# Two small loads at the head, and routing pieces in other steps, in a fused attention and mixture-of-experts kernel

## The chip, the cores and the metric

The kernel runs on one core of a Trainium2 chip. The metric is the device time of one execution in microseconds (us). TensorE (PE in the rows), VectorE (DVE), ScalarE (ACT), GpSimd (POOL) and SyncE (SP) run their own instruction lists and meet at semaphores; SyncE issues most of the DMAs.

## The reference

Four sequences (B = 4) of 1024 tokens with 256 features, 16 heads of 16, 8 experts with a hidden size of 512, two experts for each token. Cut to what matters:

```python
mod = (silu(c) @ wmod).reshape(4, 6, 1, -1)          # sa, ca, ga, sb, cb, gb
h = layernorm(x) * (1 + ca) + sa
x = x + ga * (causal_attention(h, wq, wk, wv) @ wo.T)
h = layernorm(x) * (1 + cb) + sb
xn = h * rsqrt(mean(h * h) + 1e-6) * norm_scale
top, idx = top_k(xn @ w_router.T, 2);  weights = softmax(top)
ffn = sum_k weights[k] * ((u * silu(gate)) @ w_down[idx[k]].T)   # u, gate = split(xn @ w_up[idx[k]].T)
x = x + gb * (ffn + h)
```

## The kernel before

`modulation` makes the columns of `mod`. `front` holds all of the attention and the routing; `experts` runs 71 tiles of 128 tokens through the weights of the expert that owns each, and adds the results to the output by indirect DMA.

`front` begins with nine steps (`steps`) over half sequences: normalise, project to queries and keys in three bf16 parts each, store the parts, project the values. SyncE then loads "stacks" of parts (`load_stacks`: 12 DMAs for one group of four heads). The row maxima of the first 62 score units are made in here too.

The attention loop has 16 groups (`GROUPS`; batch b, head group g) of 24 steps (`STEPS`; six units of keys and queries by four heads). A step c makes on TensorE two score units for the maxima of a later group (line 600; a ring of three PSUM banks, `in_ring`), the scores themselves (line 720), and in odd steps the products with the values (line 697, `weigh`). VectorE takes the maxima (lines 1115 and 1117), ScalarE the exponentials (line 799), GpSimd cuts the diagonal blocks (line 993). In step 18 the maxima are turned into rows (`turn`), which SyncE stores into the stacks for the next group (`store_maxima`); TensorE needs them in step 0 of that group.

The routing of a half sequence h (512 tokens; halves 0 to 5 in the loop, 6 and 7 behind it, `INSIDE` = 6) is spread over the same steps by hand. `first_step(h)` is step 14 of group 2h + 3, `rel` counts the steps from there, and each engine's `route_at` says what it does at which `rel`. So rel 10 to 33 is an even group and rel 34 to 57 the odd one after it. The pieces, in order: `take_recips` (one over the softmax sums, rel 3), `divide`, `project_out` ("op", two parts of the output projection on TensorE), `add_x`, `take_stats`, `aggregate`, `take_rstd` (GpSimd), `minus_mean`, `take_z` (ScalarE), `modulate`, `transpose_half` ("xt"), `take_squares`, `take_rrms` (GpSimd), `route_scores` ("sc"), `find_best`, `choose`, `ranks` ("rk"), `take_slots`, `positions`, `take_xn`, `take_ratio`, `columns`, `take_product` and `add_base`, then the scatter of the rows by GpSimd (rel 66 and on). "op", "xt", "sc" and "rk" take banks of the same ring of three as the maxima:

```python
OP_AT, XT_AT, SC_AT, RK_AT = (16, 18), (32, 34), 38, 42
def first_step(h):
    return STEPS * (2 * h + 3) + 14
```

Every engine works its list in order. On SyncE the body of a group (`body`, inside `front`) stores the outputs of a group (`store_out`), and in odd groups from the third on calls `begin_half(h)`, which before the change stores the base of the half before, loads the modulation's rows for a new batch, waits for the outputs to have landed, and loads the softmax sums, the outputs `ot_in` and `x`; then come `store_maxima` and `return_recips`. The `x` of halves 0 to 6 lies in one buffer (`x1`). The router's weights `wr` and the norm's `scol` are loaded behind `steps` and behind the stacks (lines 560 and 561); VectorE scales `wr` by `scol` (line 1449) ahead of the attention loop, and TensorE waits for that (`wr_ready`).

Of the kernel before, what the change touches and what calls it, by code (L numbers as in the profile page):

```python
# [29 lines left out]
KC = D // P  # L30
# [49 lines left out]
STEPS = NU * HPG  # L80
# [34 lines left out]
OP_AT, XT_AT, SC_AT, RK_AT = (16, 18), (32, 34), 38, 42  # L115
# [167 lines left out]
def front(nc, keep, dram, w, halved):  # L283


    with ExitStack() as ctx:
# [66 lines left out]
        x1 = lambda h: xr[h == INSIDE + 1]  # L353
# [46 lines left out]
        def _(sp):  # L400
# [65 lines left out]
            def load_x(h):  # L466

                b, u = divmod(h, 2)
                sp.dma_start(x1(h)[:], dram["x"][b, u * BLK:(u + 1) * BLK, :].rearrange("(n p) d -> p n d", p=P)).then_inc(rt["x_in"], 16)
# [18 lines left out]

# [40 lines left out]
            def body(b, g, nxt):  # L529
                i = G * b + g  # L530
                h = (i - 3) // 2 if i % 2 and i >= 3 else None
                if i == GROUPS - 1:
# [4 lines left out]
                    load_x(INSIDE + 1)  # L537
# [22 lines left out]
            sp.dma_start(wr[:], dram["wr"]).then_inc(rt["small_in"], 16)  # L560
            sp.dma_start(scol[:], dram["scale"]).then_inc(rt["small_in"], 16)
# [230 lines left out]
        def _(act):  # L792
# [120 lines left out]
            def route_at(i, c):  # L913

                for h, rel in halves_at(i, c):
                    if rel == 25 or rel == 26:
                        take_z(h, rel - 25)
                    if rel == XT_AT[0] or rel == XT_AT[1]:
                        take_transposed(h, rel // XT_AT[1])
                    if rel == 33 or rel == 35:  # L920
                        take_squares(h, rel // 35)
                    if rel == 44 or rel == 45:
                        take_xn(h, rel - 44)
                    if rel == 46:
# [61 lines left out]
        def _(pl):  # L986
# [59 lines left out]
            def route_at(i, c):  # L1046
# [4 lines left out]
                for h, rel in halves_at(i, c):  # L1051
                    if rel == 22:
                        take_rstd(h)
                    if rel == 42:
# [53 lines left out]
        def _(dve):  # L1108
# [285 lines left out]
            def route_at(i, c):  # L1394

                for h, rel in halves_at(i, c, INSIDE + 1):
# [4 lines left out]
                    if rel == 14 or rel == 15:  # L1401
                        divide(h, rel - 14)
# [451 lines left out]
```

## Time and profile before

| | us |
|---|---|
| three runs: lowest, median, highest | 1166.56, 1169.61, 1171.75 |
| the profiled execution's own time | 1165.66 |
| its span, first to last instruction | 1163.7 |
| busy TensorE, VectorE, ScalarE, GpSimd | 990.4, 780.8, 570.9, 434.7 |
| mean granted clock of TensorE, share of 2.4 GHz | 0.937 |
| head up to the first exponential of the attention | 176.7 |
| attention loop, up to its last product with the values | 176.7 to 719.3 |
| routing of the last two halves, up to the first expert's load | 719.3 to 789.1 |
| experts | 789.1 to the end |

A row of the timeline reads: start, duration, engine, line of the program, instruction, what it writes and reads, how often; in brackets the idle time of the engine before it and what ended that. "SPq" is SyncE issuing a DMA. A window row reads: stretch, its length, then for each engine its busy time and its number of instructions, and the granted clock, the DMA engines' busy share and their GB/s. Matmul ends are modelled, so TensorE's busy time is an upper bound of its work.

### The profile page before, as it was taken

How to read it: one execution, taken by the hardware profiler on the slowest of the kernel's cores; microseconds unless marked ns; L12 is line 12 of the kernel's file. 1: busy time of each engine (PE TensorE's matmuls, PEld its weight loads, DVE VectorE, ACT ScalarE, POOL GpSimd, SP SyncE). 2: the span in 40 equal slices, each digit the busy share in tenths (PEclk: the TensorE clock that was granted, in tenths of full speed). 3: DMA queues.
4: the chain of work that ended last, by engine and by line, in shares of the span. 5: the costliest groups of instructions: out<-in, count | busy, mean ns of one | idle time of the engine just before them, and what ended most of it. 6: DMA issues, size and time to landing. Idle time of an engine off the chain costs nothing. (4 is left out here: it accounts for less than half of the span.)

```text
span 1163.7 us, 20490 instructions
## 1 busy us (share of the span) xinstructions
PE 990.4 (85%) x5994; PEld 571.0 (49%) x5995; DVE 780.8 (67%) x2460; ACT 570.9 (49%) x938; POOL 434.7 (37%) x568
## 2 busy tenths in 40 slices
PE   4898919998999989899889886515999999999995
PEld 2454403332333323333233321414888888888884
DVE  3657608887888888988988754775555555555552
ACT  1554406666666756657667486534333333333331
POOL 1333202222222425234252343261555555555553
PEclk9999959999999999999999987656999999999998
DMA  4486290446435475452755215641444444444443
GB/s 153 140 226 145 91 145 6 70 66 116 84 52 123 74 140 115 65 127 63 145 102 215 80 30 169 237 145 30 80 81 81 81 81 81 79 80 81 78 81 50
DMA packets 85692, 118.96 MB, mean 102 GB/s; under 512 B 16017, under 2 KB 60566, under 8 KB 83958
## 3 DMA queue, kind: packets, MB, share of 16 engines
q1 hardware_dynamic: 68918, 91.03, 33.6%
q0 software_dynamic: 16704, 27.08, 13.0%
q8 instruction: 34, 0.56, 0.2%
q14 instruction: 36, 0.29, 0.1%
HBM read 77.02 MB, written 39.53 MB: 100 GB/s over the span
## 5 line engine op out<-in xcount | busy, mean ns | idle before, releaser
L799 ACT ACTIVATE att_prob<-att_ps 128x384 f32<-128x384 f32 (+2 forms) x384 | 303.1, 813 | 202.0 <-PE att_ps L720 199.5
L600 PE MATMUL att_ps<-att_ks,att_qs 96*128 96x512 bf16 (+3 forms) x768 | 248.3, 336 | 62.8 <-DVE rte_wr L1449 26.4
L720 PE MATMUL att_ps<-att_qs,att_ks 98*128 98x512 bf16 (+3 forms) x768 | 240.7, 335 | 8.7 <-ACT att_prob L799 6.8
L1115 DVE CUSTOM_DVE_ANT_0 att_masked<-att_ps,mask 128x128 bf16<-128x128 f32 (+3 forms) x512 | 236.0, 482 | 16.2 <-PE att_ps L600 15.5
L993 POOL TENSOR_SCALAR_AFFINE_SELECT att_prob<-att_prob 128x256 f32<-128x256 f32 x256 | 108.3, 424 | 367.8 <-ACT att_prob L799 366.8
L600 PEld LDWEIGHTS att_ps<-att_ks,att_qs 96*128 96x128 bf16 x768 | 75.4, 98 | 279.0 <-issue 94.5
L1117 DVE TENSOR_REDUCE att_negmax<-att_ps 128x1 f32<-128x512 f32 x256 | 175.6, 686 | 30.9 <-PE att_ps L600 28.9
L697 PE MATMUL att_ps<-att_prob,att_vs 128*32 128x512 f32 (+3 forms) x1536 | 170.1, 516 | 1.1 <-POOL att_prob L993 0.6
L1727 POOL DMA_INDIRECT exp_gb<-batch_gates,exp_batch x71 | 70.0, 985 | 159.1 <-DVE exp_y L1744 86.0
L1718 POOL DMA_INDIRECT out<-exp_y,exp_token x71 | 112.6, 1586 | 35.1 <-issue 26.3
L1638 PE MATMUL exp_ps<-wuh,exp_xth 128*128 x284 | 119.4, 420 | 1.1 <-DVE exp_xtl L1749 1.1
L1761 DVE TENSOR_TENSOR exp_h<-exp_h,exp_ps 128x512 f32<-128x512 f32 x71 | 48.8, 687 | 104.4 <-PE exp_ps L1640 104.4
L1639 PE MATMUL exp_ps<-wul,exp_xth 128*128 x284 | 113.0, 398 | 0.0
L1640 PE MATMUL exp_ps<-wuh,exp_xtl 128*128 x284 | 112.7, 397 | 0.0
L720 PEld LDWEIGHTS att_ps<-att_qs,att_ks 98*128 98x128 bf16 x768 | 74.3, 100 | 64.8 <-ACT att_prob L799 30.8
L1693 ACT ACTIVATE exp_hth<-exp_ps 128x512 fp32r<-128x512 f32 x71 | 42.5, 598 | 108.3 <-PE exp_ps L1619 108.3
L1628 PE MATMUL exp_ps<-wdh,exp_hth 128*128 x284 | 85.8, 302 | 2.1 <-DVE exp_htl L1753 1.6
L1630 PE MATMUL exp_ps<-wdh,exp_htl 128*128 x284 | 79.3, 279 | 0.0
L1629 PE MATMUL exp_ps<-wdl,exp_hth 128*128 x284 | 79.3, 279 | 0.0
L1071 POOL TENSOR_TENSOR prj_parts<-prj_rest,prj_parts 128x512 bf16<-128x512 f32 x32 | 37.8, 1190 | 92.1 <-ACT prj_parts L829 92.1
L1700 ACT ACTIVATE exp_h<-exp_ps 128x512 f32<-128x512 f32 x71 | 42.4, 598 | 57.4 <-PE exp_ps L1640 57.4
L1689 ACT ACTIVATE exp_xth<-exp_ps 128x256 fp32r<-128x256 f32 x71 | 27.3, 385 | 86.2 <-PE exp_ps L1613 86.2
(193 smaller groups left out, 1507.1 us busy)
## 6 DMA issues: line engine op xcount, KB each, us to landing
att_qs<-q_parts SPq DMA_DIRECT2D x96, 128.0 KB, 4.6
att_ks<-k_parts SPq DMA_DIRECT2D x96, 128.0 KB, 6.8
exp_x<-x_by_expert SPq DMA_DIRECT2D x71, 129.0 KB, 2.1
wu<-in_wu SPq DMA_DIRECT2D x8, 1024.0 KB, 8.4
q_parts<-prj_parts SPq DMA_DIRECT2D x16, 384.0 KB, 2.5
k_parts<-prj_parts SPq DMA_DIRECT2D x16, 384.0 KB, 2.6
prj_x<-in_x SPq DMA_DIRECT2D x8, 512.0 KB, 5.1
rte_x<-in_x SPq DMA_DIRECT2D x8, 512.0 KB, 5.9
```

The costliest lines, as they stand in the source:

```text
L600: return nc.tensor.matmul(ps[:, bank, 0:n], qs[g][0:PRODUCTS * DH, head, qt * P:(qt + 1) * P], ks[g][0:PRODUCTS * DH, head, k0:k0 + n], st ...
L697: ins = nc.tensor.matmul(ps[32 * head:32 * head + 32, O, q0 - qb * BLK:BLK], vs[g][:, kt, head], prob[s % 2][:, head, col:col + n], start= ...
L720: ins = nc.tensor.matmul(ps[:, bank, at:at + width], ks[g][0:ROWS, head, kt * P:(kt + 1) * P], qs[g][0:ROWS, head, q0:q0 + width], start=T ...
L799: nc.scalar.activation(prob[s % 2][:, head, 0:n], ps[:, ST + 2 * (c % 2):ST + 2 * (c % 2) + 2, :].rearrange("p a n -> p (a n)")[:, 0:n], A ...
L993: nc.gpsimd.affine_select(out=both, in_=both, pattern=[[0, 2], [1, P]], compare_op=ALU.is_ge, fill=0.0, base=0, channel_multiplier=-1).the ...
L1115: return nc.vector.tensor_tensor_reduce(masked[v][:, 0:n], ps[:, bank, 0:n], keep["mask"][:, BLK - n:], -1.0, -MASKED, ALU.add, ALU.min, out)
L1117: return nc.vector.tensor_reduce(out, ps[:, bank, 0:n], AX.X, ALU.max, negate=True)
L1628: nc.tensor.matmul(ps[:, Y + v, 0:D], hth[:, k], high, start=hc == 0, stop=False)
L1638: nc.tensor.matmul(out, xth[:, k], high, start=kc == 0, stop=False)
L1639: nc.tensor.matmul(out, xth[:, k], low, start=False, stop=False)
L1640: ins = nc.tensor.matmul(out, xtl[:, k], high, start=False, stop=kc == KC - 1)
L1718: pl.indirect_dma_start(dram["out"], bass.IndirectOffsetOnAxis(ap=token[u][:], axis=0), y[u % 2][:], None, compute_op=ALU.add).then_inc(s[ ...
```

## The change

Five things, all in `front`:

- SyncE loads `wr` and `scol` behind the rows of ones at the head, ahead of `steps`.
- `x1` alternates between two buffers by the parity of h; `load_x(h)` waits for the base of half h - 2.
- In SyncE's body, `store_base` and `load_rows` leave `begin_half` for a new function `change_rows`, called after `return_recips`; the load of `ot_in` waits for the squares of the half before; the `x` of half 7 is loaded later in the last group.
- The table of numbers that places "op", "xt", "sc" and "rk" moves them from even to odd steps, and the pieces on VectorE, ScalarE and GpSimd move with them, further apart. `take_product` now stands ahead of `find_best` and of `take_slots`, a `take_stats` ahead of the second `add_x`, and `add_base` goes from rel 46 and 47 to 52 and 54.
- In the last two groups `up_low` (the low part of the weights) begins three steps later.

```diff
-OP_AT, XT_AT, SC_AT, RK_AT = (16, 18), (32, 34), 38, 42
+OP_AT, XT_AT, SC_AT, RK_AT = (17, 19), (37, 39), 41, 45
...
-        x1 = lambda h: xr[h == INSIDE + 1]
+        x1 = lambda h: xr[h % 2]
...
             def load_x(h):
+                if h >= 2:
+                    sp.wait_ge(rt["base_ready"], 2 * (h - 1))
...
             def begin_half(h):
                 b, u = divmod(h, 2)
-                if h:
-                    store_base(h - 1)
-                if u == 0:
-                    load_rows(b)
                 sp.wait_ge(o_stored[u], FREE + 16 * OUTS * G * (b + 1))
                 load_sums(h, h, H)
                 if h < INSIDE:
+                    if h:
+                        sp.wait_ge(rt["ms_ready"], 2 * h)
                     sp.dma_start(ot_in[:], ...)
                 load_x(h)
+
+            def change_rows(h):
+                if h:
+                    store_base(h - 1)
+                if h % 2 == 0:
+                    load_rows(h // 2)
...
+            sp.dma_start(wr[:], dram["wr"]).then_inc(rt["small_in"], 16)
+            sp.dma_start(scol[:], dram["scale"]).then_inc(rt["small_in"], 16)
             steps(step)
...
                     return_recips(INSIDE + 1, INSIDE, 12)
-                    load_x(INSIDE + 1)
...
                     return_recips(h, h + (h == INSIDE), H)
+                    change_rows(h)
                 if i == GROUPS - 1:
+                    load_x(INSIDE + 1)
                     load_up(6)
...
-            sp.dma_start(wr[:], dram["wr"]).then_inc(rt["small_in"], 16)
-            sp.dma_start(scol[:], dram["scale"]).then_inc(rt["small_in"], 16)
             sp.dma_start(wo[:], dram["wo"]).then_inc(rt["wo_in"], 16)
```

Where each piece stands, as `rel`, before and after (the rest of the diff is this table in code):

| engine | piece | before | after |
|---|---|---|---|
| VectorE | divide, two | 14, 15 | 13, 15 |
| VectorE | add_x, two | 16, 18 | 17, 19 |
| VectorE | take_stats, two; aggregate | 19, 20; 21 | 19, 21; 23 |
| GpSimd, VectorE | take_rstd; minus_mean | 22; 24 | 24; 26 |
| ScalarE | take_z, two | 25, 26 | 27, 28 |
| VectorE | modulate, four | 28, 29, 30, 31 | 30, 31, 33, 35 |
| ScalarE | take_squares, two | 33, 35 | 34, 38 |
| ScalarE | take_transposed, two | 32, 34 | 37, 39 |
| GpSimd | take_rrms | 42 | 40 |
| VectorE | find_best; choose | 38; 40 | 41; 43 |
| VectorE | take_product, two | 41, 44 | 41, 45 |
| VectorE | take_slots; positions | 42; 43 | 45; 47 |
| ScalarE | take_xn, two; copy_xn; take_ratio | 44, 45; 47; 46 | 43, 44; 47; 48 |
| VectorE | scale_gap; columns | 45; 48 | 46; 50 |
| VectorE | add_base, two | 46, 47 | 52, 54 |

On SyncE's queue ahead of the attention loop, before (the last stacks, then the small loads; `in_wr` and `in_scale` are the inputs, `wo` the output weights):

```order
L406 DMA att_qs<-q_parts 16x4x1024 x6
L406 DMA att_ks<-k_parts 16x4x1024 x6
L406 DMA att_qs<-q_parts 16x4x1024 x6
L406 DMA att_ks<-k_parts 16x4x1024 x6
L560 DMA rte_wr<-in_wr 128x16
L561 DMA rte_scol<-in_scale 128x2
L562 DMA wo<-in_wo 128x512
```

and now, at the head:

```order
L501 DMA prj_x<-in_x 128x4x256 x2
L528 DMA att_ks<-ones 1x32x128 x8
L529 DMA rte_wr<-in_wr 128x16
L530 DMA rte_scol<-in_scale 128x2
L501 DMA prj_x<-in_x 128x4x256 x2
```

The two loads moved past eight loads of `x`, all stores of parts and all stacks.

On SyncE's queue in the last group, from the output's store to the one after it, before (`rte_base` is half 5's base, `rte_rows` the modulation's rows, `rte_sums` and `rca` the sums of half 6 and their reciprocals):

```order
L434 DMA ot<-att_out_sb 16x512 x4
L436 DMA weight_sums<-att_out_sb 4x512
L474 DMA out<-rte_base 128x4x256
L458 DMA rte_rows<-modulation_rows 128x768
L442 DMA rte_sums<-weight_sums 128x64
L469 DMA rte_x<-in_x 128x4x256
L449 DMA one_over_sums<-rte_sums 128x64
L453 DMA rca<-one_over_sums 128x1x512 x2
L491 DMA wu<-in_wu 128x2048
```

and now:

```order
L434 DMA ot<-att_out_sb 16x512 x4
L436 DMA weight_sums<-att_out_sb 4x512
L442 DMA rte_sums<-weight_sums 128x64
L471 DMA rte_x<-in_x 128x4x256
L449 DMA one_over_sums<-rte_sums 128x64
L453 DMA rca<-one_over_sums 128x1x512 x2
L476 DMA out<-rte_base 128x4x256
L458 DMA rte_rows<-modulation_rows 128x768
L471 DMA rte_x<-in_x 128x4x256
L498 DMA wu<-in_wu 128x2048
```

The base and the rows went behind the reciprocals' copies, and the `x` of half 7 came in behind them. In the earlier odd groups they move in the same way.

On TensorE at the first "op" product of half 1 (group 6, steps 6 and 7; `rte_wog` are the output weights with the gate), before:

```order
L600 MATMUL att_ps<-att_ks,att_qs 128x384
L720 MATMUL att_ps<-att_qs,att_ks 128x256
L600 MATMUL att_ps<-att_ks,att_qs 128x512
L720 MATMUL att_ps<-att_qs,att_ks 128x128
L651 MATMUL att_ps<-rte_wog,otm 128x256 x4
L600 MATMUL att_ps<-att_ks,att_qs 128x512
L720 MATMUL att_ps<-att_qs,att_ks 128x256
L600 MATMUL att_ps<-att_ks,att_qs 128x128
L720 MATMUL att_ps<-att_qs,att_ks 128x128
L697 MATMUL att_ps<-att_prob,att_vs 32x384 x4
```

and now:

```order
L608 MATMUL att_ps<-att_ks,att_qs 128x384
L728 MATMUL att_ps<-att_qs,att_ks 128x256
L608 MATMUL att_ps<-att_ks,att_qs 128x512
L728 MATMUL att_ps<-att_qs,att_ks 128x128
L608 MATMUL att_ps<-att_ks,att_qs 128x512
L728 MATMUL att_ps<-att_qs,att_ks 128x256
L608 MATMUL att_ps<-att_ks,att_qs 128x128
L728 MATMUL att_ps<-att_qs,att_ks 128x128
L659 MATMUL att_ps<-rte_wog,otm 128x256 x4
L705 MATMUL att_ps<-att_prob,att_vs 32x384 x4
```

The product moved by one step, from ahead of two score units to ahead of the products with the values.

## Rows read from the trace of the kernel before

**Rows 1.** The waits of the whole run: who waited for whom: us in total, times, longest

```profile
PE att_ps L600 <- DVE rte_wr L1449: 26.4, 1, 26.4
DVE rte_sums L1245 <- DMA rte_sums<-weight_sums: 17.0, 7, 4.6
```

**Rows 2.** The timeline from 147 to 177 us, the end of the head

```profile
147.10 0.59 SPq L424 DMA_DIRECT2D att_qs<-att_max_mid  x1
...
159.61 0.43 SPq L561 DMA_DIRECT2D rte_scol<-in_scale  x1
...
174.58 0.36 DVE L1449 TENSOR_SCALAR rte_wr<-rte_wr,rte_scol 128x8 f32<-128x8 f32 x2 [25.48 <-DMA rte_scol<-in_scale]
...
175.05 0.48 PE L600 MATMUL att_ps<-att_ks,att_qs 96*128 96x384 bf16 x1 [26.42 <-DVE rte_wr L1449]
...
176.74 0.92 ACT L799 ACTIVATE att_prob<-att_ps 128x896 f32<-128x896 f32 x1 [26.44 <-PE att_ps L720]
```

**Rows 3.** DMA issues from 120 to 200 us: count, KB each, us to landing

```profile
att_qs<-att_max_mid SPq DMA_DIRECT2D x1, 8.0 KB, 2.0
```

**Rows 4.** Busy time by stretch: the stop, then groups 1, 6, 9 and 13

```profile
149.10:175.02 25.92, 0.00 (x0) 0.00 (x1) 0.36 (x3) 1.19 (x1) 0.00 (x0) 0.54 1.03 130
205.38:233.85 28.47, 27.83 (x194) 9.38 (x193) 24.32 (x84) 19.45 (x26) 7.01 (x17) 1.00 0.45 72
...
365.97:401.81 35.84, 32.64 (x215) 12.83 (x214) 31.20 (x101) 22.90 (x36) 16.71 (x27) 1.00 0.52 97
474.06:507.65 33.59, 31.54 (x228) 11.79 (x227) 30.31 (x120) 23.24 (x38) 8.33 (x19) 1.00 0.55 110
613.94:651.92 37.98, 32.86 (x228) 11.98 (x227) 30.39 (x120) 23.23 (x37) 7.82 (x18) 0.96 0.56 206
```

**Rows 5.** The timeline of TensorE in group 6, at three routing pieces

```profile
372.93 1.96 PE L651 MATMUL att_ps<-rte_wog,otm 128*128 128x256 f32 x8 [0.55 <-issue]
...
394.62 0.39 PE L600 MATMUL att_ps<-att_ks,att_qs 96*128 96x512 bf16 x1 [0.63 <-DVE att_max_mid L1123]
...
398.66 0.52 PE L658 MATMUL att_ps<-ident,za 128*128 128x128 f32 x3 [0.72 <-DVE za L1305]
```

**Rows 6.** The timelines of VectorE and GpSimd in groups 6 and 9

```profile
370.72 1.22 POOL L993 TENSOR_SCALAR_AFFINE_SELECT att_prob<-att_prob 128x256 f32<-128x256 f32 x2
...
370.75 0.92 DVE L1261 TENSOR_TENSOR otm<-otm,rca 128x512 f32<-128x512 f32 x1
...
372.14 0.68 DVE L1261 TENSOR_TENSOR otm<-otm,rca 128x512 f32<-128x512 f32 x1
...
374.93 0.69 DVE L1271 TENSOR_TENSOR rte_x<-att_ps,rte_x 128x512 f32<-128x512 f32 x1 [1.02 <-PE att_ps L651]
...
480.37 0.39 DVE L1314 MAX8 rte_best<-att_ps 128x8 f32<-128x8 f32 x4 [1.01 <-PE att_ps L667]
```

**Rows 7.** The timelines of VectorE and SyncE at the sums of halves 0, 2, 5

```profile
286.10 0.55 DVE L1245 RECIPROCAL rte_sums<-rte_sums 128x64 f32<-128x64 f32 x1 [3.99 <-DMA rte_sums<-weight_sums]
...
424.66 0.33 SPq L442 DMA_DIRECT2D rte_sums<-weight_sums  x1
...
428.33 0.55 DVE L1245 RECIPROCAL rte_sums<-rte_sums 128x64 f32<-128x64 f32 x1 [1.44 <-DMA rte_sums<-weight_sums]
...
641.96 0.55 DVE L1245 RECIPROCAL rte_sums<-rte_sums 128x64 f32<-128x64 f32 x1 [3.21 <-DMA rte_sums<-weight_sums]
```

**Rows 8.** The timelines of VectorE, SyncE and TensorE from 713 to 733 us

```profile
713.58 0.55 DVE L1245 RECIPROCAL rte_sums<-rte_sums 128x64 f32<-128x64 f32 x1 [4.60 <-DMA rte_sums<-weight_sums]
...
716.60 1.30 SPq L453 DMA_DIRECT2D rca<-one_over_sums  x2
...
718.40 0.86 PE L697 MATMUL att_ps<-att_prob,att_vs 128*32 128x256 f32 x16 [0.58 <-POOL att_prob L993]
...
724.52 1.29 DVE L1261 TENSOR_TENSOR ot<-ot,rca 128x512 f32<-128x512 f32 x2 [10.39 <-DMA rca<-one_over_sums]
...
725.92 6.43 PE L651 MATMUL att_ps<-rte_wog,ot 128*128 128x256 f32 x16 [6.66 <-issue]
```

More of the change, by code:

```diff
@@ L915, in route_at @@
                 for h, rel in halves_at(i, c):
-                    if rel == 25 or rel == 26:
-                        take_z(h, rel - 25)
+                    if rel == 27 or rel == 28:
+                        take_z(h, rel - 27)
                     if rel == XT_AT[0] or rel == XT_AT[1]:
                         take_transposed(h, rel // XT_AT[1])
[L920 to L924, printed above, removed]
+                    if rel == 34 or rel == 38:
+                        take_squares(h, rel // 38)
+                    if rel == 43 or rel == 44:
+                        take_xn(h, rel - 43)
+                    if rel == 48:
                         take_ratio(h)
@@ L1051, in route_at @@
                 for h, rel in halves_at(i, c):
-                    if rel == 22:
+                    if rel == 24:
                         take_rstd(h)
-                    if rel == 42:
+                    if rel == 40:
                         take_rrms(h)
@@ L1400, in route_at @@
                         continue
-                    if rel == 14 or rel == 15:
-                        divide(h, rel - 14)
-                    if rel == OP_AT[0] or rel == OP_AT[1]:
-                        add_x(h, rel // OP_AT[1])
-                    if rel == 19 or rel == 20:
-                        take_stats(h, rel - 19)
+                    if rel == 13 or rel == 15:
+                        divide(h, rel // 15)
+                    if rel == OP_AT[0]:
+                        add_x(h, 0)
@@ L1407, in route_at @@
+                    if rel == OP_AT[1]:
+                        take_stats(h, 0)
+                        add_x(h, 1)
                     if rel == 21:
+                        take_stats(h, 1)
+                    if rel == 23:
                         aggregate(h)
-                    if rel == 24:
+                    if rel == 26:
                         minus_mean(h)
-                    if rel == 28 or rel == 30:
-                        modulate(h, (rel - 28) // 2, 0)
-                    if rel == 29 or rel == 31:
-                        modulate(h, (rel - 29) // 2, 1)
+                    if rel == 30 or rel == 33:
+                        modulate(h, rel // 33, 0)
@@ L1415, in route_at @@
+                    if rel == 31 or rel == 35:
+                        modulate(h, rel // 35, 1)
                     if rel == SC_AT:
+                        take_product(h, 0)
                         find_best(h)
-                    if rel == 40:
+                    if rel == 43:
                         choose(h)
                     if rel == RK_AT:
+                        take_product(h, 1)
                         take_slots(h)
-                    if rel == 41 or rel == 44:
-                        take_product(h, rel // 44)
@@ L1423, in route_at @@
-                    if rel == 43:
+                    if rel == 46:
+                        scale_gap(h)
+                    if rel == 47:
                         positions(h)
-                    if rel == 45:
-                        scale_gap(h)
-                    if rel == 46 or rel == 47:
-                        add_base(h, rel - 46)
-                    if rel == 48:
+                    if rel == 50:
                         columns(h)
+                    if rel == 52 or rel == 54:
+                        add_base(h, rel // 54)
@@ L1431, in route_at @@
                 if i == GROUPS - 1 and c == 7:
                     take_recips(INSIDE + 1, INSIDE, 12)
-                m = (STEPS * i + c - STEPS * (GROUPS - 2) - 19) // 2
-                if c % 2 and 0 <= m < 2 * KC:
+                m = (STEPS * i + c - STEPS * (GROUPS - 2) - 22) // 2
+                if c % 2 == 0 and 0 <= m < 2 * KC:
                     up_low(m)
```

## The prediction

> **What bounds the kernel now.** I read the waits first, then the stretch where the longest of them stands, then busy time by stretch, then single engines at the places the change touches. The waits of the whole run [rows 1] show one long stop: TensorE waits once, 26.4 us, for the `wr` that VectorE scales with `scol`. The timeline [rows 2] shows why. SyncE issues the last store of the first maxima rows at 147.10, then 24 stack loads, and only at 159.61 the 1 KB of `scol`; VectorE comes on at 174.58 after 25.48 idle, TensorE at 175.05, and the first exponential starts at 176.74. In the stretch between, TensorE and VectorE do nothing while the DMA engines are full at 130 GB/s (the first line of [rows 4]): two tiny loads stand behind 3.1 MB.
>
> Its other four lines are stretches, each from one group's first exponential to the next group's: a group without routing, the even and the odd group of a half of the routing, and a later odd group. They give two readings. Without routing a group takes 28.47, TensorE 27.83 of it: 0.64 idle. With it 35.84 (32.64 busy, 3.20 idle) and 33.59 (31.54 busy, 2.05 idle). So a half costs 35.84 + 33.59 - 2 x 28.47 = 12.49, of which TensorE's own work is 8.52 and **3.97 is lost to other engines**. Nothing that only moves pieces can gain more than that 3.97 a half.
>
> **The head.** Two loads are moved up, their instructions and sizes stay. In the new place SyncE goes on to wait for the first normalised block, so the two issues (0.43 each [rows 2]) cost nothing; if that cover were gone, 0.9 us of the head. What is late next? The attention's start also needs the two maxima rows, whose last store is issued at 147.10 and lands some 2.0 later [rows 3], at 149.1, and VectorE's last maximum, which ends at 149.10, where the first stretch of [rows 4] starts. Then come the two scalings, 0.36 in all [rows 2], and 0.1 of passing on: TensorE starts at about 149.55 instead of 175.05, and the first exponential at 150.7 instead of 176.74. That is **26.0**. Bounds: 25.0 if start-up costs another microsecond, 26.4 (the whole wait).
>
> The 24 loads then run under the attention. The third group's stacks are the first 12, 1.57 MB, at 130 GB/s done some 12 us after 147.7; they are asked for at step 17 of 24 of the first group, about 17/24 of 28.47 after 150.7, at 171. So they are covered by 11 us.
>
> **The routing's pieces.** No instruction is added; the question is which of the 3.97 a half goes. TensorE has gaps at three such places [rows 5]: 0.55 ahead of the `op` product (the ring's bank is held behind a divide), 0.63 after the maxima rows (VectorE has a modulation in front), 0.72 ahead of the transposes of `z` (the last modulation). VectorE is idle for 1.02 while TensorE makes `op`, and for 1.01 while it makes the router's scores [rows 6].
>
> - `op` goes to odd steps, where the products with the values follow, so that VectorE can add and free the bank under them, and a `bn_stats` pair stands between the two adds. Of 0.55, and of as much again after the second part, I take 0.7 back.
> - The modulations are spread over seven steps instead of four and the transposes come two steps after the last: of 0.63 and 0.72, I take 0.9.
> - Scores and ranks have a base product in front on VectorE, where it waited 1.01, and the ranks now fall where ScalarE's copies of `xn` are the longest work: I take 0.8.
> - Against this the two base adds go to the steps of the maxima rows (18 and 20), where VectorE has no free time for 2 x 0.69, and ScalarE gets squares, transposed copies and `take_out` close together: minus 0.6.
>
> Together **1.8 a half, 11.0** for six halves (the bounds: 0, and 3.97 x 6 = 23.8; below nothing too, since ScalarE's 22.90 + 23.24 - 2 x 19.45 = 7.24 a half [rows 4] may come onto the path). I take a value nearer the middle because each gap has a named piece that goes, and each piece a new neighbour.
>
> A divide takes 0.92 and, 1.4 later, another 0.68 [rows 6]: the first runs beside two of GpSimd's cuts, which begin at 370.72. The Trainium skill (SBUF — State Buffer, Who interferes with whom) says that a VectorE instruction with two SBUF inputs contends with a GpSimd instruction that reads SBUF, and that the second to issue is blocked. The moved base adds, which so far stood in steps without cuts, now stand in steps with cuts; by that rule each of them would cost up to 0.24 more, 2.9 over six halves, and the sum would be 8.1 instead of 11.0.
>
> **What else the moves pass.** `change_rows` goes past the maxima rows and the copies on SyncE's queue; the rows are asked for 25 steps later, the stored base 34, so both are covered. The two new waits there (the squares of the half before, the base of the half before that) are for work at least seven steps old when SyncE comes; behind them stand the maxima rows. On GpSimd `rstd` now stands behind seven scatters instead of five, and the aggregate it waits for comes two steps later: even. The four weight splits of `up_low` move into the last group, where VectorE has no maxima left: nothing.
>
> **The sums.** VectorE waits 17.0 us for `rte_sums` [rows 1]. 4.60 of it falls in the last group [rows 8], 3.99 in the first half, 1.44 in the third, 3.21 in the sixth [rows 7]. Now SyncE first stores the base of the half before and loads the modulation's rows, and the sums queue behind these: issued at 424.66, they let VectorE on at 428.33 [rows 7], 3.7 later. With `change_rows` behind, about 2 us as for the maxima rows [rows 3]: at 426.7, where VectorE came free at 428.33 - 1.44 = 426.9. The third half's stop goes, and the fifth's. The first's 3.99 stays: no base was ahead of it, and it waits for the output's landing behind the next batch's stacks. The sixth's goes in small part, since four 1 MB weight loads are ahead. What follows such a stop goes with it: the stretch of the sixth takes 37.98 against 33.59, at a granted clock of 0.96 against 1.00. Of 1.44, about 1 for the fifth (out of the 3.76 that the rows leave of the 17.0 for the other waits) and 4.39 for the sixth, all in all 6.8, I take **4.5**; a faster group makes VectorE ask earlier, so part of the wait comes back.
>
> **The tail.** In the last group the sums of half 6 are taken at 713.58 after a wait of 4.60; their reciprocals' copies are issued at 716.60, and the divide runs at 724.52, 7.9 later; then TensorE starts `op` at 725.92 after 6.66 idle [rows 8]. Base and rows no longer stand ahead of the sums, so these come perhaps 2.9 earlier (2 us after the issue); they now stand behind the copies, together with the last `x` and the weights, so the 7.9 may grow or shrink. TensorE's last attention product starts at 718.40 and runs 0.86, so no more than 6.6 can come back. Everything up to the experts hangs on this chain. I take **3.0**, between 0 and 6.6, nearest to the 2.9 of the sums.
>
> **Sum.** 26.0 + 11.0 + 4.5 + 3.0 = 44.5. The profiled execution took 1165.66 (span 1163.7, 2 us around it): 1121.2. It lies 3.95 under the median of the runs, 1169.61, so I say **1122**.
>
> **The rivals.**
>
> - *The pieces gain nothing.* VectorE's work a group stays the same (31.20 of 35.84 [rows 4]) and the gaps only wander: to the transposed copies behind `take_out`, to the base adds at the maxima rows. For it: VectorE is near full in even groups. Against: its 1.0 waits at `op` and at the scores are real and have a cover now. Half of the sums' term goes with it: 1165.7 - 26 - 2.2 - 3 = 1134.
> - *All of the loss goes.* 26.4 + 23.8 + 6.8 + 6.6 = 63.6: 1102. For it: each gap of [rows 5] has its piece moved. Against: the base adds.
> - *The start is given back in part.* The 24 loads come slower than 130 GB/s because the attention's first stores mix in, and the second group's maxima rows queue behind them. Then TensorE stops at step 17 for up to the end of all loads, 174.5 against 171, and once more for the rows, some 3.5 each: 1121 + 7 = 1128. Against: 11 us of cover.
> - *Slower.* ScalarE becomes the bound: `z`, squares, copies and `xn` now fall in steps with a 0.9 us exponential each, so that all of its 7.24 a half stands on the path on top of what does today. 6 x 7.24 = 43.4 more, and no 11.0: 1165.7 - 33.5 + 43.4 = 1176. It would make the kernel slower than before from 33.5 / 6 = 5.6 a half. Against: in an odd group ScalarE has 23.24 of 33.59, ten idle microseconds to take it in.
>
> That the change doesn't do what it says can be ruled out for the head: in the order of SyncE's instructions both loads stand behind the `ones` rows.
>
> **How the numbers follow.** My forecast has 0.58, "gain nothing" 0.20, "all goes" 0.12, "given back" 0.06, slower 0.04. The predicted time is the forecast's. Its own range is 1112 to 1132, by the bounds of the pieces and of the tail; the range reaches to 1104 (most of "all goes") and to 1138 ("gain nothing" on the scale of the median). Some 0.5% is what a measurement of this kernel tells from no change (1166.56 to 1171.75 in three runs). Faster by more than that 0.97, since every case but the last keeps at least 18 of the head; within it 0.01; slower 0.02, half of the last case.
>
> **What would show it right or wrong.** Head: no wait of TensorE on `wr` over 1 us, the first exponential near 150.7, the groups after it at 28.47. Pieces: even groups near 34, odd ones near 33.5 without a stop at the sums, TensorE idle 2 us or less in each; the waits of VectorE for `op`'s second part and for the scores well under 1.0. Sums: no wait for them in the third and fifth half, 4 in the first. Tail: VectorE's wait for the sums of half 6 near 1.7 instead of 4.60, the divide still about 8 after the copies' issue, and the time from the last attention product to the experts some 3 shorter. The prediction is wrong if the first group still waits over 5 us, or if a pair of groups with routing takes over 69.4, what it takes now.

## The result, and the profile after

The changed kernel takes 1139.51 us (median) against 1168.37: a ratio of 0.9746, interval 0.9714 to 0.9778. It is faster by 28.9, where 44.5 was forecast, and 1.5 above the range. One of its four executions, at a mean granted clock of 0.733, took 1284.43 and is not in the ratio; the median of the other three is 1138.86, so that each difference from the changed kernel's median below is uncertain by 0.7 for this alone. Its profiled execution takes 1138.34, its span 1136.3.

The waits of the whole run (engine, line, releaser; us in total, times, longest):

```profile
DVE ot L1269 <- DMA rca<-one_over_sums: 8.3, 1, 8.3
DVE rte_sums L1253 <- DMA rte_sums<-weight_sums: 4.3, 3, 3.6
PE att_ps L608 <- DVE rte_wr L1460: 1.0, 1, 1.0
DVE otm L1269 <- DMA rca<-one_over_sums: 0.6, 1, 0.6
```

TensorE's wait for `wr` fell from 26.4 to 1.0 and VectorE's for the sums from 17.0 to 4.3 [rows 1]. The last line is new: a first divide, now at rel 13, waits for the copies of the reciprocals.

The timelines of VectorE and ScalarE at the end of the head:

```profile
148.87 0.37 DVE L1460 TENSOR_SCALAR rte_wr<-rte_wr,rte_scol 128x8 f32<-128x8 f32 x2
...
150.29 0.92 ACT L807 ACTIVATE att_prob<-att_ps 128x896 f32<-128x896 f32 x1 [0.27 <-PE att_ps L728]
```

The first exponential starts at 150.29 (forecast 150.7) where it started at 176.74 [rows 2]: 26.45 earlier.

Busy time by stretch, groups 1, 5, 8, 9 and 13 (5, 9 and 13 are odd groups of a half, 8 an even one; columns as in [rows 4]):

```profile
178.63:207.10 28.47, 27.83 (x194) 9.38 (x193) 24.32 (x84) 19.45 (x26) 7.01 (x17) 1.00 0.49 72
304.30:340.08 35.78, 32.52 (x232) 12.18 (x231) 31.50 (x123) 24.34 (x42) 8.32 (x19) 1.00 0.48 90
...
411.69:445.96 34.27, 32.13 (x210) 12.14 (x209) 30.21 (x98) 21.07 (x30) 16.51 (x27) 1.00 0.56 118
445.96:483.32 37.36, 34.13 (x232) 12.55 (x231) 31.85 (x123) 24.46 (x43) 8.32 (x19) 0.95 0.49 93
589.36:626.67 37.31, 34.12 (x232) 12.55 (x231) 31.80 (x123) 24.45 (x42) 7.76 (x18) 0.95 0.53 194
```

A group without routing is as before. An even one takes 34.27 instead of 35.84, near the forecast 34. An odd one takes 35.78 at full clock and 37.3 where the granted clock sinks, where 33.59 stood and 33.5 was forecast. A pair at full clock takes 34.27 + 35.78 = 70.05: over 69.4, which the prediction named as the sign that it is wrong. The loop itself, from the first exponential to the end of the last product with the values, takes 695.44 - 150.29 = 545.15 (the last product is in the rows below), 2.6 more than before (719.26 - 176.74 = 542.52): the net gain lies outside it.

The timelines of VectorE, SyncE and TensorE behind the last group:

```profile
687.54 0.55 DVE L1253 RECIPROCAL rte_sums<-rte_sums 128x64 f32<-128x64 f32 x1 [0.16 <-DMA rte_sums<-weight_sums]
...
691.12 1.30 SPq L453 DMA_DIRECT2D rca<-one_over_sums  x2
...
694.58 0.86 PE L705 MATMUL att_ps<-att_prob,att_vs 128*32 128x256 f32 x16 [0.58 <-POOL att_prob L1001]
...
697.72 1.29 DVE L1269 TENSOR_TENSOR ot<-ot,rca 128x512 f32<-128x512 f32 x2 [8.29 <-DMA rca<-one_over_sums]
...
699.12 5.38 PE L659 MATMUL att_ps<-rte_wog,ot 128*128 128x256 f32 x16 [3.68 <-issue]
```

The sums are waited for 0.16 instead of 4.60, the divide comes 6.6 after the copies' issue instead of 7.9, and TensorE idles 3.68 instead of 6.66 [rows 8]: 3.0, the forecast number; whether for the forecast reason is taken up below.

### The profile page after: what moved, and what is told of

It reads as the page before. It is cut to its first block and busy times, and to the rows that moved or that the text cites. A ratio compares the mean times of both kernels' runs of the same rounds, so it can differ in the third digit from the quotient of the medians.

```text
span 1136.3 us, 20490 instructions
## 1 busy us (share of the span) xinstructions
PE 994.1 (87%) x5994; PEld 568.9 (50%) x5995; DVE 785.1 (69%) x2460; ACT 567.1 (50%) x938; POOL 434.5 (38%) x568
```

## The experiments

"A pair" is an even and an odd group of one half, both at full clock, from the windows of that kernel's trace; "clock" is the mean granted clock of the profiled execution. Each experiment ran four times. Runs of one kernel lie up to 10.5 apart (e9, 1131.3 to 1141.9), and the kernel before, measured beside the experiments, had medians of 1167.8 to 1170.4; so a difference of a few us between two medians is weak by itself. Most equal groups of one trace at full clock agree to 0.02 (in e14 four odd ones take 35.63 or 35.64), so the pairs are the finer measure.

| kernel | median us | a pair | clock |
|---|---|---|---|
| before | 1168 | 35.84 + 33.59 | 0.937 |
| changed | 1139.5 | 34.27 + 35.78 | 0.951 |
| e1_head_only | 1142.8 | | 0.948 |
| e2_base_back | 1144.1 | 34.27 + 35.91 | 0.943 |
| e3_pieces_before | 1131.8 | 35.84 + 33.56 | 0.952 |
| e4_sp_before | 1149.5 | | 0.941 |
| e5_op_before | 1138.6 | 34.54 + 35.79 | 0.947 |
| e6_ranks_late | 1145.8 | | 0.938 |
| e7_base_late | 1136.9 | | 0.948 |
| e8_modulate | 1146.0 | | 0.945 |
| e9_even_late | 1135.5 | 35.84 + 34.33 | 0.954 |
| e10_odd_early | 1138.6 | | 0.939 |
| e11_mix | 1132.4 | 34.54 + 35.27 | 0.947 |
| e12_xt_two_later | **1127.8** | 34.55 + 34.27 | 0.953 |
| e13_after_even | 1139.4 | 34.26 + 35.51 | 0.951 |
| e14_after_even_base | 1134.4 | 34.27 + 35.64 | 0.947 |

### The parts by themselves

**e1_head_only**: the kernel before, with the two loads at the head.

```diff
+            sp.dma_start(wr[:], dram["wr"]).then_inc(rt["small_in"], 16)
+            sp.dma_start(scol[:], dram["scale"]).then_inc(rt["small_in"], 16)
             steps(step)
...
-            sp.dma_start(wr[:], dram["wr"]).then_inc(rt["small_in"], 16)
-            sp.dma_start(scol[:], dram["scale"]).then_inc(rt["small_in"], 16)
             sp.dma_start(wo[:], dram["wo"]).then_inc(rt["wo_in"], 16)
```

> The kernel before with wr and scol loaded at the head and nothing else. In the changed kernel the first exponential came at 150.29 instead of 176.74, 26.45 earlier. If the head is a term by itself, this kernel takes 1168.4 - 26.4 = 1142, and the attention behind it takes the 541 us that it takes before. Then all the other parts together are worth only 1142 - 1139.5 = 2.5. Rival: the stacks, now under the attention, take some of it back (the changed kernel's first groups show nothing of that), then 1145 or more, and the other parts are worth more than the changed kernel shows.

1142.8: moving the two loads alone is worth 25.6. That is a net. In its trace the first exponential comes 26.8 earlier (149.95), the loop is 4.6 longer (547.2, with more time at the lower clock), and what follows the last product is 3.5 shorter (440.9 instead of 444.4).

**e2_base_back**: the changed kernel, base adds as before.

```diff
-                    if rel == 52 or rel == 54:
-                        add_base(h, rel // 54)
+                    if rel == 46 or rel == 47:
+                        add_base(h, rel - 46)
```

> The changed kernel with the two base adds back at rel 46 and 47. Theory A: the adds at rel 52 and 54 stand where VectorE has the maxima rows to turn, the sums' reciprocals and the maxima all at once; the five later halves take 2.1 us more in rel 48 to 57 than before without a stop at the sums, and the adds at rel 46 and 47 cost 0.3 at most. Then 1139.5 - 6 x 1.8 = 1129. Theory B (the rival on record, the pieces gain nothing): VectorE is full in these groups wherever the adds stand, and the time stays within 3 us of 1139.5.

1144.1: slower by 4.6. Theory A falls, and B's bound of 3 doesn't hold either. The pair is no shorter (70.18 against 70.05). What is longer are three even groups (36.71, 37.92 and 36.55), whose first divide waits for the copies of the reciprocals. The timelines of VectorE and TensorE in group 6 of this kernel, and the window from where the clock sinks:

```profile
344.73 0.87 DVE L1269 TENSOR_TENSOR otm<-otm,rca 128x512 f32<-128x512 f32 x1 [1.18 <-DMA rca<-one_over_sums]
```

```profile
346.25 0.28 PE L608 MATMUL att_ps<-att_ks,att_qs 96*128 96x256 bf16 x1 [2.25 <-DVE att_negmax L1125]
```

```profile
347.90:351.30 3.40, 3.39 (x12) 2.19 (x11) 2.13 (x8) 0.98 (x2) 1.22 (x3) 0.51 1.05 168
```

VectorE stops for 1.18, TensorE for 2.25, and 1.7 after TensorE has gone on the granted clock is at its lower level for 3.4.

**e3_pieces_before**: the changed kernel, all of the table's pieces where they stood before.

```diff
-OP_AT, XT_AT, SC_AT, RK_AT = (17, 19), (37, 39), 41, 45
+OP_AT, XT_AT, SC_AT, RK_AT = (16, 18), (32, 34), 38, 42
...
```

> The changed kernel with all routing pieces where they stood before: the head's loads, the two buffers of x and SyncE's new order alone. The stops at the sums then go as in the changed kernel, where VectorE waits 4.3 us for them instead of 17.0. Of the groups before, the third, fifth and sixth half's odd ones take 2.8, 1.0 and 4.4 over the 33.59 of an undisturbed one, and the part behind the attention is 3.6 shorter in the changed kernel: 1142 - 8.2 - 3.6 = 1130. That would make it 9 faster than the changed kernel, and the moved pieces a loss. By theory B (moving pieces costs and gains nothing) it takes the 1139.5 of the changed kernel, and SyncE's order is worth only 2.5.

1131.8, 7.7 less than the changed kernel: the moved pieces are a loss. Against e1, SyncE's new order, the two buffers and the later `x` and `up_low` are together worth 10.9.

**e4_sp_before**: e2 with the base's store and the rows' load back in `begin_half`.

```diff
             def begin_half(h):
+                if h:
+                    store_base(h - 1)
+                if u == 0:
+                    load_rows(b)
...
-                    change_rows(h)
```

> The second kernel of this call with SyncE's order of before in the odd groups: the base stored and the modulation's rows loaded ahead of the sums. It undoes the part on the sums under the new places of the pieces. If the sums' part is worth what the stops and the tail show, 8.2 + 3.6, this kernel takes 1129 + 12 = 1141. If the stops are hidden now because VectorE comes to the sums later, it stays within 3 of the second kernel.

1149.5, 5.4 over e2, with runs that overlap (1143.8 to 1151.8, and 1140.9 to 1146.5): under the new places the order alone is worth about half of the 10.9, which holds the buffers and the later loads as well.

### The pieces

**e5_op_before**: the changed kernel, divides to `take_z` as before (rel 14 to 26).

```diff
-OP_AT, ... = (17, 19), ...
+OP_AT, ... = (16, 18), ...
-                    if rel == 13 or rel == 15:
-                        divide(h, rel // 15)
+                    if rel == 14 or rel == 15:
+                        divide(h, rel - 14)
...
```

> The changed kernel with the first part of the routing where it stood before: divides at rel 14 and 15, op at rel 16 and 18, statistics, rstd, minus_mean and z at rel 19 to 26. In the changed kernel the steps rel 14 to 23 take 5.16 us a half more than the same steps of a group without routing, and 5.18 with the pieces of before: nothing. So 1139.5, within 2. If the even group's gain (34.27 against 35.84) came from op, the time rises by 6 x 1.6 = 9, to 1149.

1138.6: no difference beyond the spread. The even group takes 34.54 instead of 34.27, so the move of "op" and its neighbours is worth 0.27, and the rest of the even group's 1.57 belongs to the modulations and transposes.

**e6_ranks_late**: e3 with scores, ranks and their pieces as in the change.

```diff
-OP_AT, XT_AT, SC_AT, RK_AT = (16, 18), (32, 34), 38, 42
+OP_AT, XT_AT, SC_AT, RK_AT = (16, 18), (32, 34), 41, 45
...
```

> The kernel with the pieces of before (1131.8), with only the last part as in the change: scores at rel 41, ranks at 45, what belongs to them on VectorE and ScalarE as in the change, the base adds left at rel 46 and 47. Theory C: an odd step already holds a product with the values, so a routing product there leaves VectorE without new score units for both, and the work behind it is pushed into the steps of the maxima rows. The steps rel 41 to 57 take 6.1 to 6.3 over a plain group in the two kernels with the change's places and 3.2 with those of before; 1.1 of that goes at rel 38, where the scores stood. So 6 x 1.8 = 11 more, 1143. Rival D: the loss comes from the transposes and the modulations that are spread into the odd group (rel 33 to 39), then 1132 here.

1145.8, a loss of 14, and rival D falls as the only cause (e11 and e12 come back to its share). But where it goes is not where theory C put it: in every odd group from group 5 on the granted clock is low from about the scores on for 3.4 to 10.2. The window in group 7 where it is low:

```profile
387.70:394.50 6.80, 6.80 (x24) 2.23 (x25) 5.42 (x24) 3.58 (x5) 0.45 (x1) 0.50 1.08 145
```

TensorE is busy throughout, at half speed.

**e7_base_late**: e3 with the base adds at rel 52 and 54 (the edit of e2, the other way round).

> The kernel with the pieces of before (1131.8), with only the base adds at rel 52 and 54. Theory C: the adds fill what VectorE has free ahead of the next maxima rows, and with ranks and positions early it has room at neither place for nothing: at rel 52 to 56 they cost 1.6 a half (0.62 + 0.73 + 0.23 in the changed kernel), at 46 and 47 they cost 0.5. So 6 x 1.1 = 7 more, 1138. Had the earlier try been the whole truth (adds at either place cost the same), 1132.

1136.9: 5.1 more. In group 5 the part from rel 48 on takes 13.11 instead of 12.24, and the odd groups 5 to 13 are all at a clock of 0.95, where three of e3's five are at 1.00.

**e8_modulate**: e3 with the modulations at rel 28, 29, 31, 33.

```diff
-OP_AT, XT_AT, SC_AT, RK_AT = (16, 18), (32, 34), 38, 42
+OP_AT, XT_AT, SC_AT, RK_AT = (16, 18), (33, 36), 38, 42
...
```

> The kernel with the pieces of before (1131.8), with only the modulations spread: rel 28, 29, 31 and 33 instead of 28 to 31, the transposes of z at 33 and 36 instead of 32 and 34, the squares a step or two later. The steps rel 24 to 33 take 0.88 over a plain group with the change's spread and 2.18 before. If that gain stands by itself, up to 6 x 1.3 = 8 less, 1124. If it is only pushed on to the steps behind (rel 34 to 42), 1132.

1146.0, far off both. The design was at fault: each of the two transposes needs all four modulations, the last of which stands in the same step 33. TensorE's wait for them (waits of the whole run, of this kernel and then of e3):

```profile
PE att_ps L666 <- DVE za L1313: 8.4, 5, 1.7
```

```profile
PE att_ps L666 <- DVE za L1313: 3.6, 5, 0.7
```

That is 4.8 of the 14.2 more that it takes; the rest was not taken apart.

**e9_even_late** and **e10_odd_early**: e6 with scores and ranks at (40, 44) and at (37, 41), the second with the small pieces behind them as before.

> The kernel with scores and ranks late (1145.8), with both one step earlier: scores at rel 40, ranks at 44, steps without a product with the values; best, choice, slots and positions a step earlier with them. Theory C (a routing product in an odd step joins with the product with the values and leaves VectorE without score units): most of the 14 over the pieces of before goes, 1134 to 1137. Theory E (only lateness counts, since the work ends in the steps of the maxima rows): two of the three steps of delay remain, so two thirds of the 14, 1141.

> The same last part early, but in odd steps: scores at rel 37, ranks at 41, product with the scores as in the change, the work behind them as before. Theory C: the parity is what costs, so about the 14 of the late odd places, 1141 to 1146. Theory E: early is as good as before, 1131 to 1133.

1135.5 and 1138.6, with 1131.8 for (38, 42) and 1145.8 for (41, 45): odd steps cost 7 early and 10 late, late places 4 in even steps and 7 in odd ones (the 4 within the spread of e9's runs). Both theories hold in part. At full clock the odd group of e9 takes 0.77 more than that of e3 (34.33 against 33.56). The odd steps' price shows in the clock: the mean clocks are 0.954, 0.952 for the even places, 0.939, 0.938 for the odd ones, and the odd groups 5 to 13 stand at 0.86 to 0.95 in e6 and e10, at 1.00 but for one in e9.

**e11_mix** and **e12_xt_two_later**: modulations and transposes later, with scores at 40 (upon e9) and at 38 (upon e3). The edit of the second:

```diff
-OP_AT, XT_AT, SC_AT, RK_AT = (16, 18), (32, 34), 38, 42
+OP_AT, XT_AT, SC_AT, RK_AT = (16, 18), (34, 36), 38, 42
-                    if rel == 28 or rel == 30:
-                        modulate(h, (rel - 28) // 2, 0)
                     if rel == 29 or rel == 31:
-                        modulate(h, (rel - 29) // 2, 1)
+                        modulate(h, (rel - 29) // 2, 0)
+                    if rel == 30 or rel == 32:
+                        modulate(h, (rel - 30) // 2, 1)
...
```

> The even late places (rel 40 and 44) with the modulations spread as in the change (rel 30, 31, 33, 34) and the transposes of z at rel 36 and 38. The change's even groups take 34.27 instead of 35.84; if that gain goes with the modulations and the odd group doesn't pay for it, this takes 6 x 1.6 = 9 less than the kernel with scores at rel 40 and ranks at 44, 1126 to 1130. If the odd group pays (the modulation's 0.9 of VectorE that falls in it comes on the path), it gains nothing against that kernel.

> The pieces of before (1131.8) with the modulations one step later (rel 29 to 32) and the transposes two steps later (rel 34 and 36); scores stay at rel 38. Before, the modulations and the transposes cost 0.70 at rel 29, 1.44 at 32, 0.48 and 0.36 behind, 3.0 a half in all. The transposes need all four modulations, which are then two steps old. If the waits go: 0.8 a half, 1127. If VectorE is full there and only the place of the wait changes: 1132.

1132.4 and 1127.8. e11 gains 3 of the 9, within the spread of e9's runs; by the pairs its odd group pays 0.94 of the even one's 1.30. e12 beats both kernels, with a ratio to before of 0.9644 (0.9606 to 0.9683). Groups 8 and 9 of it:

```profile
406.83:441.38 34.55, 32.08 (x211) 12.28 (x210) 30.61 (x99) 21.52 (x31) 16.95 (x27) 1.00 0.57 120
441.38:475.65 34.27, 32.06 (x232) 12.22 (x231) 30.65 (x122) 24.52 (x42) 8.38 (x19) 1.00 0.52 92
```

The even group has 1.30 of the change's 1.57, the odd one pays 0.71 (34.27 against 33.56).

**e13_after_even** and **e14_after_even_base**: the changed kernel with scores and ranks at (40, 44), and that with the base adds of e2.

> The changed kernel itself, with scores and ranks one step earlier, at rel 40 and 44, even steps without a product with the values (choice and positions one step earlier too). In the changed kernel's trace three of the five odd groups have the granted clock at 0.5 for 3.4 us from the scores' product on, and take 37.31 to 37.37 where the one at full clock takes 35.78. Theory F: the place of the scores brings the low clock, and that is its main price. Then the low stretches at the scores go, and with them 3 x 1.5, and 0.5 a half for VectorE without units: 1139.5 - 7.6 = 1132. If the transposed copies at rel 39 hold the scores back, 0.5 a half less of it, 1135. Rival: the late base adds are all that counts in the changed kernel, 1139.

> The kernel of this call with the base adds back at rel 46 and 47 as well. With scores and ranks at odd steps that made the changed kernel 4.6 slower, though the base adds alone, put late, made the kernel with the pieces of before 5.1 slower. If the adds' late place is a loss of its own, hidden there by low clock at other places, this takes 3 to 5 less than the other kernel of this call, 1127 to 1131. If VectorE is as full at rel 46 to 48, it takes the same, within 2.

1139.4 and 1134.4. Theory F falls: the place of the scores alone does not change the time, and at full clock an odd group is 0.27 shorter (35.51 against 35.78). Three odd groups with a low clock became one, but with 13.7 us of it, again from just behind the scores on (the window of the low clock, and group 11 without it):

```profile
456.20:469.90 13.70, 13.70 (x64) 4.25 (x65) 8.92 (x35) 9.05 (x12) 0.09 (x1) 0.50 0.64 95
520.72:556.23 35.51, 32.55 (x232) 11.92 (x231) 31.62 (x123) 24.34 (x43) 9.91 (x20) 1.00 0.50 95
```

That group takes 40.66. By the medians the base adds' late place costs 5 here too, but the traces do not show it: the runs overlap (1132.1 to 1138.3, and 1137.1 to 1142.5), the profiled spans are 1136.3 and 1136.7, and at full clock the late adds make the odd group 0.13 shorter (35.51 against 35.64), as in the changed kernel against e2 (35.78 against 35.91). First divides wait for the copies in both kernels (2.2 and 3.7 in all), as in e2.

## Why the prediction was wrong

**Head, 26.0: right.** 26.45 in the trace; e1's 25.6 is the net of 26.8 and of what changed behind it. The stacks under the attention were covered.

**Sums, 4.5, and tail, 3.0: near in number, in part by luck.** With the head these are 33.5 of the forecast; without the moved pieces (e3) the kernel is 36.5 faster than before by the medians and 34.1 by the spans. VectorE's waits for the sums are 17.6 in e1 and 6.8 in e3; the first half's stop stayed (3.6 in the changed kernel), as forecast, but the sixth's, forecast to go in small part, went entirely in the changed kernel and to 0.9 in e3. The new order's own share is not shown: from e1 to e3 the loop shrinks by 9.5 (547.2 to 537.7), from before, which runs e1's program there, by 4.8 (542.5). Group 11, for one, takes 37.89 at a clock of 0.91 in e1, 34.61 at 1.00 before and 33.60 at 1.00 in e3. The tail's 3.0 came without its forecast cause. In e1, where the order is the old one and VectorE still waits 4.16 for the last sums, the divide comes 5.5 after the copies' issue instead of 7.9, TensorE idles 3.56, and from the last exponential's end on it takes 442.4, as the changed kernel does (before: 445.9). Why the copies land sooner there stays open.

**Pieces, 11.0: the step that failed.** (Six times 1.8 is 10.8; the sum would be 44.3.) They cost 7.7 (e3 against the changed kernel), and 0.65 a pair at full clock (69.40 against 70.05) where 1.8 was to come off. The rival "the pieces gain nothing", 1138 on the scale of the median, is the nearest to the result, and the pieces did worse than that. The forecast counted the gaps that go in the even group as gained and had no cost for the work that the moves push into the odd group. Its terms:

- `op` 0.7 and the modulations 0.9 a half: the even group became 1.57 shorter in the trace, near the 1.6, but by luck in the parts: 0.27 for the first (e5) and 1.3 for the second. And most of the 1.3 is not a gain: VectorE's busy time falls by 0.85 in the even group and rises by 1.14 in the odd one (31.06 and 30.36 in e3, 30.21 and 31.50 in the changed kernel). With the modulations and transposes alone moved, the even group gains 1.30 and the odd one pays 0.94 (e9 to e11) or 0.71 (e3 to e12).
- Scores and ranks, plus 0.8, and base adds, minus 0.6: the odd group, forecast to gain 0.2 by these, became 2.2 longer at full clock. The windows of an odd group in e9, e11, e14 and e2 (a line each), which with e3 and the changed kernel make a ladder, one move at a time:

```profile
444.51:478.84 34.33, 31.61 (x228) 11.54 (x227) 30.49 (x120) 23.05 (x37) 8.57 (x19) 1.00 0.53 101
```

```profile
447.18:482.45 35.27, 32.40 (x232) 11.84 (x231) 31.55 (x123) 24.46 (x43) 9.09 (x19) 1.00 0.50 90
```

```profile
448.83:484.47 35.64, 32.62 (x232) 11.93 (x231) 31.37 (x123) 24.52 (x43) 8.66 (x19) 1.00 0.47 89
```

```profile
303.98:339.89 35.91, 32.43 (x232) 12.26 (x231) 31.25 (x123) 24.48 (x42) 8.34 (x19) 1.00 0.46 88
```

From e3's 33.56: scores, ranks and their pieces two steps later, still in even steps, plus 0.77 (e9); modulations and transposes later, plus 0.94 (e11); `op` and its neighbours, the last modulation and the transposes one step on, plus 0.37 (e14); scores and ranks from even to odd steps, plus 0.27 (e2); the base adds late, minus 0.13 (the changed kernel, 35.78). So three quarters of the 2.2 is the price of putting pieces later in the odd group, in whichever step; the base adds, forecast as a cost, are none there. Groups 5 in four parts (rel 34 to 37, 38 to 43, 44 to 47, 48 to 57), of e3 and of the changed kernel:

```profile
306.66:311.62 4.96, 4.96 (x43) 2.47 (x41) 4.45 (x13) 4.96 (x11) 1.50 (x4) 1.00 0.01 2
311.62:321.23 9.61, 8.59 (x75) 3.87 (x74) 8.39 (x44) 4.05 (x7) 3.59 (x8) 1.00 0.72 114
321.23:327.98 6.75, 6.16 (x40) 1.67 (x42) 6.68 (x26) 6.75 (x11) 0.00 (x0) 1.00 0.83 114
327.98:340.22 12.24, 11.81 (x79) 3.78 (x79) 10.83 (x41) 7.48 (x12) 3.26 (x8) 1.00 0.36 105
```

```profile
304.30:309.69 5.39, 4.83 (x36) 1.77 (x34) 5.04 (x16) 5.17 (x10) 2.08 (x5) 1.00 0.00 0
309.69:319.82 10.13, 9.64 (x70) 4.73 (x70) 7.83 (x39) 5.76 (x14) 2.97 (x7) 1.00 0.78 119
319.82:325.66 5.84, 5.42 (x48) 2.19 (x48) 5.74 (x24) 5.84 (x10) 0.00 (x0) 1.00 0.80 112
325.66:340.08 14.42, 12.63 (x81) 3.50 (x79) 12.89 (x48) 7.58 (x12) 3.27 (x8) 1.00 0.31 94
```

Up to rel 47 both need 21.3. Behind it the changed kernel needs 14.42 instead of 12.24, 2.18 more, with 2.06 more of busy VectorE. The base adds at rel 52 and 54 do not explain it: with them back in front (e2) this part takes 14.53. In rel 38 to 43 VectorE is idle for 2.30 instead of 1.22. The timeline of VectorE there (group 9 of the changed kernel) shows two of these idle times, behind the transposes at rel 39 and at the scores at rel 41:

```profile
453.99 0.56 DVE L1123 CUSTOM_DVE_ANT_0 att_masked<-att_ps,mask 128x384 bf16<-128x384 f32 x1 [1.46 <-PE att_ps L608]
...
455.89 0.69 DVE L1386 TENSOR_TENSOR rte_base<-za,rte_rows 128x512 f32<-128x512 f32 x1
...
457.32 0.39 DVE L1322 MAX8 rte_best<-att_ps 128x8 f32<-128x8 f32 x4 [0.74 <-PE att_ps L675]
```

A routing product in an odd step is followed by the products with the values; VectorE uses up its score units, has nothing in its list ahead of the next unit (1.46 idle), and with a base product in front still waits 0.74 for the scores. The forecast saw the cover for the 1.01 and not that a long product also takes the next units away. But by the ladder this costs 0.27 for the scores and ranks and at most 0.37 for the transposes. The larger part goes with the later places: up to rel 47 nothing is lost, and the 2.18 appear behind it. That VectorE (31.50 busy of 35.78) is what makes late work dear there, as the rival "the pieces gain nothing" had it, and not ScalarE's squares and copies that moved with it, is argued from the busy times and not shown.

A late base add lasts longer too (costliest groups of instructions of the changed kernel, then of e3; mean ns behind the busy time):

```profile
L1393 DVE TENSOR_TENSOR rte_base<-rte_base,rte_x 128x512 f32<-128x512 f32 x14 | 11.0, 798 | 0.0
```

```profile
L1393 DVE TENSOR_TENSOR rte_base<-rte_base,rte_x 128x512 f32<-128x512 f32 x14 | 9.5, 683 | 0.0
```

0.115 each as a mean of fourteen, 1.6 in all; two of the fourteen were not moved, and the twelve that were take 0.82 on average instead of 0.68. The Trainium skill (SBUF — State Buffer, Who interferes with whom) has a VectorE instruction with two SBUF inputs contend with a GpSimd instruction that reads SBUF. The trace agrees in the main: each of the twelve runs beside a cut of GpSimd for 0.17 to 0.5, and none of e3's twelve does, though in e7 the first add of a pair overlaps a cut by 0.2 and still takes 0.69. The price is somewhat over half of the 2.9 that was the bound, and by the minus 0.13 above the odd group does not pay it.

- The divide at rel 13 was costed at nothing. What covers the copies is the time up to the divide, and a step less is often not enough: where it stands at rel 13, VectorE waits 0.6 in the changed kernel, 3.2 in e2 and 3.7 in e14; where it stands at rel 14, not at all in e5 and at most 0.8 (e10).
- The granted clock was in no term of the pieces. In the changed kernel it is low for 3.4 in three odd groups, which then take 1.5 more than group 5 at full clock.

Added up against e3: 0.65 a pair in five halves, 3.3; the low clock at the scores, 4.7 less the 2.8 that e3 pays in two groups, 1.9; the even group with the divide's wait, 0.9; the last two groups, 1.4 (67.29 against 65.89 up to the last exponential's end). That is 7.5, where the loops of the two traces differ by 7.45 (545.14 and 537.69), their spans by 6.7 and the medians by 7.7. By the medians 25.6 came with e1 and 10.9 with e3, and 7.7 went back: 28.8 of the 28.9.

**Open.** Why the clock falls at the scores in some halves and not in others of the same trace with the same order of work. e9 shows its weight: its four runs go from 1131.3 at a mean clock of 0.955 to 1141.9 at 0.940. So of the table's differences between odd and even steps, the part that is the clock's (most of e6 against e9, nothing of the changed kernel against e13) may shift from one execution to the next; only the pairs are free of it.

## What to carry to other kernels

Judge a move over the whole repeat, an even and an odd group here: the even group showed the forecast gain (1.57 for 1.6) while the odd one lost more, because a good part of the work had only moved there. Build such a change as a ladder of single moves before believing in one reason: the reason that the timeline offers first, a product in front of another engine's long product, was worth 0.27 of the 2.2 for the scores and ranks. Where a piece is moved to be covered by a long product, count also what that engine would hand over meanwhile. And price a stop by the stretch behind it as well as by its own length.

## What the runs showed of the hardware

In the places shown here the granted clock went to its lower level (0.50 in the windows: 1.2 of 2.4 GHz) within 1.7 us after TensorE had stood or had made the scores' product (group 9 of the changed kernel: 16 matmuls of 8 columns in 1.95 us), and stayed there for 3.4 to 13.7 us while TensorE was busy. One such stretch of 3.4 cost an odd group 1.5 (37.31 to 37.36 against 35.78), in e12 0.74 (35.01 against 34.27); one of 13.7 cost 5.15 (40.66 against 35.51). A wait of another engine can bring it: in e2 VectorE's wait of 1.18 for a transfer held TensorE for 2.25, and the lower level followed. It does not always: in e13 a wait of 1.13 at the same divide had none behind it (group 6, 35.70 at 1.00).
